# Products of constant blocks put between the steps of the last row on TensorE

## The diff under test

A new function on TensorE issues `count` matrix products of 128x128 by 128x512 in 16-bit floats. Both operands are constant tiles made at the start (the signs of the two feed-forward weights). The destination is the first bank of `hid_ps`, whose last value is read by `gelu` of block 6 of the last row; the function waits for that `gelu` to be done. Eleven calls stand between steps of the last row, 48 products in all.

```diff
+            def keep_busy(count):
+                pe.wait_ge(gelu_done, MT * B - 1)
+                for _ in range(count):
+                    mm(hid_ps[:, 0, :], [(sign2[:, 0, 0:P], sign1[:, 0, 0:T])])
...
                 do(ffn1, ROWZ, 7)
                 do(ffn2, ROWZ, 5)
+                keep_busy(2)
                 do(level, ROWZ, 1)
+                keep_busy(5)
                 do(level, ROWZ, 2)
+                keep_busy(3)
                 do(level, ROWZ, 3)
+                keep_busy(3)
                 do(level, ROWZ, 4)
+                keep_busy(3)
                 do(level, ROWZ, 5)
+                keep_busy(3)
                 do(k_transpose, ROWZ)
+                keep_busy(2)
                 do(updates, ROWZ)
                 do(ffn2, ROWZ, 6)
+                keep_busy(13)
                 do(attend_states, ROWZ)
                 do(attend, ROWZ, 0)
                 do(attend, ROWZ, 1)
                 do(ffn2, ROWZ, 7)
+                keep_busy(6)
                 do(o_transpose, ROWZ, 0)
+                keep_busy(3)
                 do(o_transpose, ROWZ, 1)
+                keep_busy(5)
                 do(o_proj, ROWZ, 1)
                 do(o_proj, ROWZ, 0)
```

## The computation

```python
x = L0_attn_hidden_states                      # (16, 512, 256)
xn = _layernorm(x, axis=-1)
s = _L0_attn_ref(xn, ...)                      # RWKV-6: mixes, r/w/k/v/g, scan, group norm, gate, W_o
g = _silu(_L0_ffn_ref(xn, ...))                # binarized 256 -> 1024 -> 256 with gelu
return x + s * g

def step(S, xs):                               # the scan in _L0_attn_ref, per head (32 x 64 state)
    r_t, k_t, v_t, w_t = xs
    kv = k_t[..., :, None] * v_t[..., None, :]
    o_t = jnp.einsum('bhk,bhkv->bhv', r_t, S + u[None, :, :, None] * kv)
    S = jnp.exp(w_t)[..., None] * S + kv
    return (S, o_t)
```

## The kernel as it stood

| what | value |
|---|---|
| time, median of 3 runs (lowest to highest) | 851.38 us (849.2 to 852.19) |
| the profiled execution's own time | 850.88 us |
| span of that execution in the profile | 849.1 us |
| TensorE matmul busy, whole span | 772.2 us (91%) |
| VectorE, ScalarE, GpSimd busy | 670.1, 663.4, 528.8 us |
| mean granted TensorE clock | 0.982 |

### Its profile

One profiled execution on the slowest core, in us unless ns is written; L12 is line 12 of the kernel. 1 busy time (PEld: TensorE's weight loads), 2 busy tenths in 40 slices (PEclk: granted clock), 3 DMA queues, 4 the chain that ended last, 5 costly groups with the idle time before them and its releaser, 6 DMA issues. The chain is left out here.

```text
span 849.1 us, 23630 instructions
## 1 busy us (share of the span) xinstructions
PE 772.2 (91%) x8608; PEld 441.1 (52%) x8608; DVE 670.1 (79%) x1173; ACT 663.4 (78%) x1094; POOL 528.8 (62%) x393
## 2 busy tenths in 40 slices
PE   1879999999999999999999999999999999998755
PEld 0334645556464555656465565646455465645443
DVE  4967778878888788888888887898878888887553
ACT  5768787897978789797878879787887979786432
POOL 2657658486675848577575857756584766757321
PEclk9999999999999999999999999999999999999958
DMA  9201012030200203030020303012020302101100
GB/s 328 85 2 51 2 37 66 1 101 0 74 25 18 81 3 96 0 98 1 23 76 7 92 0 99 0 40 59 11 88 0 99 0 63 36 16 59 38 15 25
DMA packets 41115, 40.60 MB, mean 48 GB/s; under 512 B 6400, under 2 KB 39936, under 8 KB 40576
## 3 DMA queue, kind: packets, MB, share of 16 engines
q1 hardware_dynamic: 40512, 36.05, 14.1%
q10 hardware_dynamic: 576, 4.19, 1.2%
HBM read 23.45 MB, written 8.39 MB: 37 GB/s over the span
## 5 line engine op out<-in xcount | busy, mean ns | idle before, releaser
L729 POOL TENSOR_TENSOR hl<-hf,hh 128x512 f16<-128x512 f32 x128 | 153.8, 1206 | 93.2 <-ACT hf L430 91.7
L447 ACT ACTIVATE Rx<-RK 32x256 f32<-32x256 f32 x384 | 160.5, 418 | 14.3 <-PE back_ps L1346 4.9
L740 POOL TENSOR_TENSOR yy<-yt,xnT 128x1024 f32<-128x1024 f32 x80 | 160.4, 2006 | 2.6 <-DVE yt L952 2.5
L952 DVE SCALAR_TENSOR_TENSOR yt<-front_ps,xb_s,delta 128x512 f32<-128x512 f32 x160 | 112.8, 747 | 33.0 <-PE front_ps L1346 30.5
L430 ACT ACTIVATE hh<-hid_ps,b_s,alpha 128x512 f16<-128x512 f32 x128 | 99.3, 775 | 31.4 <-PE hid_ps L1346 24.3
L770 POOL TENSOR_TENSOR rs<-ss,minus_half 128x8 f32<-128x8 f32 x32 | 68.6, 2157 | 81.9 <-DVE ss L1059 81.9
L1015 DVE COPY_PREDICATED PT<-masks_s,back_ps 128x512 f32<-128x512 uint8 x96 | 87.2, 908 | 34.4 <-PE back_ps L1346 32.3
L1346 PE MATMUL hid_ps<-xh,sign 128*128 128x512 f16 x256 | 98.1, 383 | 12.4 <-POOL xl L763 7.8
L1346 PE MATMUL ffn_ps<-hh,sign 128*128 128x512 f16 x256 | 97.9, 382 | 1.3 <-POOL hl L729 1.3
L430 ACT ACTIVATE hf<-hid_ps,b_s,alpha 128x512 f32<-128x512 f32 x128 | 98.7, 771 | 0.0
L1346 PE MATMUL hid_ps<-xl,sign 128*128 128x512 f16 x256 | 98.0, 383 | 0.0
(11 more groups left out here) (119 smaller groups left out, 1536.0 us busy)
## 6 DMA issues: line engine op xcount, KB each, us to landing
xt<-in_x SPq DMA_DIRECT2D x16, 512.0 KB, 4.1
xres<-in_x SPq DMA_DIRECT2D x16, 512.0 KB, 3.8
out_y<-xres SPq DMA_DIRECT2D x16, 512.0 KB, 3.3
xps<-xph SPq DMA_DIRECT2D x128, 32.0 KB, 1.9
xps<-xpl SPq DMA_DIRECT2D x128, 32.0 KB, 1.9
Rx<-in_w_cols ACTq DMA_DIRECT2D x1, 1024.0 KB, 7.2
w_stage<-in_w_rows ACTq DMA_DIRECT2D x1, 1024.0 KB, 10.1
yy<-in_w_cols ACTq DMA_DIRECT2D x1, 1024.0 KB, 12.3
```

Source lines behind the costliest of these rows:

```text
L447: last = act.activation(dst, src, ACT.Copy)
L729: pool.tensor_tensor(hl[:, m % 2, :], hf[:, m % 2, :], hh[:, m % 2, :], ALU.subtract)\
L740: pool.tensor_tensor(yy[:, o % 2, :].rearrange("p (a t) -> p a t", a=HB), yt[:, o % 2, :].rearrange("p (a t) -> p a t", a=HB), xnT[:, :, 1 ...
L952: last = dve.scalar_tensor_tensor(yt[:, o % 2, a * T:(a + 1) * T], front_ps[:, a * T:(a + 1) * T], xb_s[:, a, k:k + 1], delta[:, a, :], AL ...
```

## On the chip

The kernel now needs 0.69% less time.

The changed kernel took 845.0 us (median of 6 executions, 843.39 to 846.33) against 850.96 us before (median of 6, 849.2 to 852.19). The ratio is 0.9931 with a 95% interval of 0.9914 to 0.9947, so 5.9 us less, by the interval 4.5 to 7.3 us. Over the six executions of the changed kernel the mean granted clock of TensorE was 0.993 to 0.998; in 27 executions of the kernel before, timed later, it was 0.979 to 0.984. The profiled execution took 844.66 us with a span of 842.9 us, and its mean granted clock is 0.998, where it was 0.982.

The account below looks back on a forecast made before the run. The last row's serial chain, with TensorE at half clock, was taken to set the end; savings of 7.0 us made 851.4 into 844.4, and a small loss to clock dips gave 845.0 us, range 842.5 to 850.

Parts of the forecast that it names:

- TensorE's steps in the last row lie on the chain that sets the end: Last row: TensorE is on the serial chain, so all savings there, 7.0 us, shorten the kernel.
- The fillers fit at full clock: Last row's waits: three products under 0.9 us in 1.01, five under 1.5 in 1.69, delaying nothing.
- TensorE's busy share in the levels would go from 58% to 75 to 80%, and the clock would mostly stay: Last row's slow stretch: added products raise TensorE from 58% to some 75 to 80% busy, mostly keeping full clock.
- The levels were to give 1.8 us, less 0.5 for ScalarE's expand: Last row: four levels save 0.44 us each, 1.8 us, of which ScalarE's expand takes back some 0.5.
- Transposes and state updates 0.9, state products 0.9, attend 1.0, projection 2.95: Last row's other steps, in us saved at full clock: about 0.9, about 0.9, 1.0 and 2.95.
- A small loss where the clock still dips: 0.6 us: A small part of the gain may be lost to clock dips, so 845.0 us instead of 844.4.
- the sum of 7.0: Savings of all last-row steps with the clock held: 7.0 us, taking 851.4 to 844.4 us.
- The way to the other side, a clock that falls all the same and fillers of twice the length: Last row: some ten calls each delay the chain by 0.3 to 0.5 us: 855 us; chance of slower 0.12.
- this case: Last row: the clock holds in the levels but falls before the projection, about 848.5 us; no separate chance given.

## Looking back

### Why the prediction was right

The main cause of the gain is TensorE's clock in the last row. Before, it was granted at 0.50 (1.2 GHz) in nearly all of 809 to 829 us and again in most of the output projection, each time behind a series of waits. These windows of the kernel before show it (start and end, length, busy us and count per engine, then granted clock, DMA share and GB/s):

```profile
808.00:812.00 4.00, 2.09 (x64) 1.77 (x64) 2.04 (x7) 3.08 (x7) 0.97 (x2) 0.59 0.01 4
...
824.00:828.00 4.00, 2.99 (x48) 2.65 (x49) 0.74 (x2) 0.00 (x0) 0.00 (x0) 0.50 0.00 0
828.00:832.00 4.00, 3.03 (x54) 2.23 (x51) 1.72 (x4) 2.12 (x4) 1.41 (x1) 0.85 0.02 4
...
836.00:840.00 4.00, 3.06 (x4) 1.52 (x5) 1.83 (x2) 0.07 (x1) 0.00 (x0) 0.51 0.00 0
840.00:844.00 4.00, 4.00 (x9) 1.51 (x7) 1.09 (x2) 0.00 (x0) 0.00 (x0) 0.64 0.00 0
```

With the added products, the fillers, in those waits the clock stayed at 1.00 (2.4 GHz), and the time from the last row's first level to the end fell from 46.30 to 39.43 us. The projection alone went from 6.62 to 3.67 us. What shows that it is the products' work and not the instructions: with the same 48 instructions, weight loads and wait but 8 columns instead of 512, the kernel took 850.29 us, a ratio of 1.0006 (0.9992 to 1.002) to the kernel before, and its mean granted clock was 0.983 to 0.986 in ten executions, where the kernel before had 0.979 to 0.984 and the changed kernel 0.993 to 0.998.

The Trainium skill, "TensorE: Matmul & The Clock Gate", Part 1, says under "What's actually happening" that "the default state is throttled, and activity releases the throttle", with 1.2 and 2.4 GHz as its two levels. The traces agree: a level took either about 0.69 or about 1.13 us, and the values in between belong to steps in which the clock changed (0.96 us at a mean grant of 0.64 in the kernel before). Near the start of every profiled execution, too, the first products of 128x512 took 0.63 us each, and the later ones 0.38; the granted clock reads 1.00 there all the same, so that column does not show this first stretch.

Point by point:

- **TensorE's steps in the last row lie on the chain that sets the end.** Right. The time from the last row's level 0 to the end fell from 46.30 to 39.43 us, and it fell only where TensorE works on the chain and had been at half clock.
- **The fillers fit at full clock.** Right. Three took 0.82 us, five 1.24, and 0.26 to 1.00 us of idle time was left ahead of the steps. That this was needed shows with every group doubled: from the second level on all steps ran at full clock, and yet the kernel took 849.21 us, 0.9991 (0.998 to 1.0002) of the time before. In its profile the overruns took 3.9 us back, and another 1.6 us went ahead of the second level, where the clock had fallen.
- **TensorE's busy share in the levels would go from 58% to 75 to 80%, and the clock would mostly stay.** Right on the clock; the share between 810 and 820 us became 84%. That the clock would stay was a guess, with no row behind it.
- **The levels were to give 1.8 us, less 0.5 for ScalarE's expand.** The net of 1.3 was right (1.29 measured at the start of the transposes), but by luck: both terms were too large and cancelled. Level 2 took 0.96 us before, as the clock fell only within it, so it gave 0.27 and not 0.44, and the four levels 1.6. The expand took back 0.28: with the change, level 5 came 1.99 us behind level 4, the two before it 1.72 and 1.71, as ScalarE had its 1.02 us of `tg` to do ahead of that expand.
- **Transposes and state updates 0.9, state products 0.9, attend 1.0, projection 2.95.** Right: 0.94, 0.88, 0.82 to the start of the output transposes (attend itself 1.01; the group norm starts on its first half), and 2.95.
- **A small loss where the clock still dips: 0.6 us.** Not shown as the reason. From the last row's first level to the end the profile gained 6.87 us, 0.13 less than the sum of 7.0, and the timed 5.9 us (4.5 to 7.3) does not tell 7.0 from 6.4. A dip there is: in a second profile of the changed kernel the clock fell at the first level of the last row, ahead of all fillers, and cost 1.04 us. But the code up to there is the same in both kernels, so that is no price of the change. The hit on 845.0 us was partly luck: the sum started from 851.38 us, and the six executions of the kernel before came to 850.96.
- **The way to the other side, a clock that falls all the same and fillers of twice the length,** did not come about. With only the first eight groups of fillers, from the levels to the state products, the clock did fall ahead of the projection, which took 6.67 us again, and the kernel 848.17 us, where 848.5 had been put on this case. With only the last three groups, from the output transposes on, levels 3 to 5 stayed at 1.13 to 1.14 us and the projection took 3.67. Neither half does the other's work.

One thing in the timed halves doesn't add up. With only the first eight groups the ratio was 0.9987 (0.9973 to 1.0001), with only the last three 0.9973 (0.9958 to 0.9989), so 1.1 and 2.3 us against 5.9 for both. In their profiles the time from the last row's first level to the end is 3.40 and 3.20 us shorter than before, together nearly the 6.87 us of the whole change. Part of the difference can be the set of runs: the halves were timed beside executions of the kernel before at 849.84 us and not 850.96, and the changed kernel was not timed beside them. A fall of the clock at the last row's first level, as seen in a further execution with the first eight groups, cost 1.1 us there, but it costs the changed kernel as much. So the cause of this difference stays open.

### What to carry to other kernels

Where a serial chain through several engines leaves TensorE waiting between short steps, look at the granted clock of that stretch and compare each step with the same step elsewhere in the kernel. If it is slower by the clock alone, independent products in the waits can buy the clock back, as they did here, at no cost as long as they end before the next step's operand is there. Size each group by the wait and by a product's time at full clock. The wait can be read from the trace before: ahead of a level it was 1.01 us before and 1.03 with the change, as VectorE sets it, and ahead of the projection 1.69 and 1.68. Every product too many is paid for: doubling them cost 3.9 us of the 6.9 gained in the profile.

### What the runs showed of the hardware that was not expected

- Ahead of the first filler the code of all kernels here is the same, and yet the clock fell there in four of eight profiled executions: at about 801 to 807 us, behind waits of 0.35, 0.99 and 0.38 us between the output transposes of one row and the levels of the next. Level 1 then started 0.5 to 1.6 us later behind level 0 than in the profile after. In the other four it stayed at 1.00. So one profile of such a kernel shows one of several courses.
- In the kernel before, no wait of TensorE between the output projection of one row and the first fall of the clock in the next row's levels was longer than 1.59 us (0.35, 0.99, 0.38, 0.87 and 1.59). The clock fell behind a series of short ones.
- Useful for sizing a group, and no surprise: fillers behind each other cost 0.216 us each at full clock: (2.97 - 0.38) / 12, from the row with 13 and the 0.38 us of one. The same page of the Trainium skill, "Wait — 56ns, not 53.3ns?", states 215.7 ns from start to start for 512 columns, which agrees.
